# Linear attention in a perceiver kernel: inverse norms by GpSimd's power, one call a tile, in place of Newton steps on VectorE

## The chip, the cores and the metric

One core of one Trainium2 chip runs the whole kernel in one launch. The metric is the device time of that launch in microseconds (us), the median of several executions.

## The reference, cut to what matters

A Perceiver-like stack of two layers over x (32 batches of 32 tokens, 256 features): cross-attention to a context, linear attention, a mixture of experts, then a second cross-attention, a Mamba-2 scan and a feed-forward part, each added to x. The change lies in the first layer's linear attention, with 16 heads of 16 features:

```python
def _l2_normalize(x):
    n = jnp.linalg.norm(x, axis=-1, keepdims=True)
    return x / jnp.maximum(n, L2_EPS)          # L2_EPS = 1e-12
qkv = x @ W_qkv.T                              # x is layer-normed
q, k, v = ...                                  # split, then into 16 heads of 16
q = softplus(_l2_normalize(q)); k = softplus(_l2_normalize(k))
kv = einsum('bhnd,bhnc->bhdc', k, v) * scale
ksum = sum(k, axis=2) + EPS
norm = 1.0 / einsum('bhnd,bhd->bhn', q, ksum)
out = einsum('bhnd,bhdc,bhn->bhnc', q, kv, norm)
```

Each token so needs 16 inverse norms for its queries and 16 for its keys.

## The kernel before, in words

The 1024 tokens are 8 tiles of 128 (4 batches each), and the tiles go in 4 pairs. Every engine has its own program, written out by hand, and the engines wait for one another by semaphores that count steps in the order of the table ORDER (`linear_vector`, `linear_gpsimd`, `linear_scalar`, `linear_tensor` are those of this loop). A wait is `eng.wait_ge(*STEPS.after("name", p))`: until step "name" of pair p is done.

The linear attention of pair p runs interleaved with the cross-attention of pair p + 1 (`nxt`): three iterations of a loop, and a fourth, written out, without a next pair but with the first two up projections of the shared expert (`shared_up`). The parts that matter, with their lines in the profile:

- TensorE (`linear_tensor`): query and key projection of both tiles (`qk_0`, `qk_1`; matmuls stand under L1483, the helper `mm`), transposes of the next pair (L1496), value projection (`v`), then the next pair's query projection (`q`), its product with the key weights (`qk`) and its scores (`sc_0`, `sc_1`). Only then come the wait for `unit1` and `softplus`, the transposes of the queries (L1600) and the products `kv`, `ks`, `at`.
- ScalarE (`linear_scalar`), in this order: squares of tile j's queries and keys (L718, `square0`, `square1`), evacuation of the next pair's transposes (L681), value blocks of tile 0 (L726), query biases of the next pair (L687), exp of both tiles behind `unit0` and `unit1` (L734), evacuation of the next pair's `qk` (L692, L693), the logarithms that end softplus (L739), value blocks of tile 1 (L726).
- VectorE (`linear_vector`): sums of 16 squares to a 128x32 tile per j (L989, `ss`; the 32 columns are 16 heads of queries and 16 of keys of tile j of the pair), the clamp at 1e-24 (L991, both tiles in one 128x64 operation), a first guess of the inverse root by two integer operations (L995, L998), three Newton steps of three operations each (L1002, L1004, L1006), and the scaling of queries and keys by the inverse norms (L1009, `unit0`, `unit1`, each 128x512 from PSUM). Behind it in its queue: row maxima of the next pair's scores (L943), evacuations of the products, the normalisation and so on. So `unit0` and `unit1` are for tile 0 and tile 1 of the pair.
- GpSimd (`linear_gpsimd`, L591): the reciprocal standard deviation of three layer norms per iteration, each of 128x2 with the power operation against a constant tile of -0.5 (L451, behind L431 on VectorE and ahead of L438), and a copy of 128x512 (L599). Later stages have the same power on 128x4 (L645) and a multiply of 128x512 (L653).
- SyncE issues the loads of the next pair's context as its buffers come free.

Of the kernel before, what the change touches and what calls it, by code (L numbers as in the profile page):

```python
# [29 lines left out]
        square0 square1 vblk0_0 vblk0_1 vblk0_2 vblk0_3 sp_exp0 sp_exp1 softplus0 softplus1 vblk1_0 vblk1_1 vblk1_2  # L30
        vblk1_3 qt_evac xnT_C""",
    "linear_vector": """
        ss0 ss1 ss_max rn_half rn_y0 rn_yy0 rn_syy0 rn_y1 rn_yy1 rn_syy1 rn_y2 rn_yy2 rn_syy2 rn_y3 unit0 unit1
        kv_evac0_0 kv_evac0_1 den_mul den rden kv_evac1_0 kv_evac1_1 at_norm x_lin lnC_stats0 lnC_stats1 lnC_mean0
        lnC_mean1 lnC_var lnC_norm0 lnC_norm1 xm0 xm1""",
    "linear_gpsimd": """
        lnC_rstd xnT_all""",
    "routing_vector": """
        logits top tops tops_down down expert onehot gate_1p gate rank_oh over7 rank novf q7 oend q obase e7 base_oh
        etab_sum base etab_min etab_n t1 etab past t2 t3 tile slot1 slot2 slot""",  # L40
# [174 lines left out]
def perceiver_kernel(nc, I, out):  # L215
    fp32, i32, u32, u8 = mybir.dt.float32, mybir.dt.int32, mybir.dt.uint32, mybir.dt.uint8
    ALU, ACT, AX = mybir.AluOpType, mybir.ActivationFunctionType, mybir.AxisListType.X
    _, CONST = host_constants()
    ctx = ExitStack()
    with ctx:  # L220
# [25 lines left out]
        K = {k: const[:, a:a + n] for k, (a, n) in CONST.items()}  # L246
# [38 lines left out]
        xm, xnT_all = a12(NT, D), a12(2, TOK)  # L285
        lg, lg_top, gate = a12(NT, E), a12(NT), a12(NT)
        work1 = at[0]
        a1, at1 = region(work1)
# [9 lines left out]

        xn = [a1(D) for _ in range(2)]
        xnT = a1(2, PW)  # L300
        ss, rn, rt = a1(2, 32), a1(2, 32), a1(2, 32)
        fqk2 = a1(2, 512)
        fqk = [fqk2[:, j, :] for j in range(2)]
        vblk = [a1(2, BT, P) for _ in range(2)]
# [77 lines left out]
        def view(a, pat, **kw):  # L382
            return a.rearrange(pat, **kw)
# [65 lines left out]
        def layer_norm_gpsimd(pool, V, G, tag, p, scratch=LN):  # L449
            pool.wait_ge(*V.after(f"{tag}_var", p))  # L450
            nc.gpsimd.tensor_tensor(scratch[3], scratch[2], K["mhalf"][:, 0:2], ALU.pow).then_inc(G.done(f"{tag}_rstd"), 1)  # L451
# [133 lines left out]
        @block.gpsimd  # L585
        def _(pool):
            pool.sem_inc(GPX.sem, GPX.round())
            pool.sem_inc(GPL.sem, GPL.round())
            pool.sem_inc(GPB.sem, GPB.round())

            def linear_gpsimd(p, nxt):  # L591

                if nxt is not None:
                    layer_norm_gpsimd(pool, VEX, GPX, "lnA", nxt, LNX)
                if nxt is not None:
                    layer_norm_gpsimd(pool, VEB, GPB, "lnB", nxt, LNB)
                layer_norm_gpsimd(pool, VEL, GPL, "lnC", p)
                pool.wait_ge(*ACL.after("xnT_C", p))
                nc.gpsimd.tensor_copy(xnT_all[:, :, bass.ds(p * PW, PW)], xnT).then_inc(GPL.done("xnT_all"), 1)  # L599

            pool.wait_ge(const_in, 16)
            layer_norm_gpsimd(pool, VEX, GPX, "lnA", 0, LNX)
            layer_norm_gpsimd(pool, VEB, GPB, "lnB", 0, LNB)
            with pool.Fori(0, NPAIR - 1) as p:
                linear_gpsimd(p, p + 1)
            linear_gpsimd(NPAIR - 1, None)

            pool.wait_ge(zero_in, 32)
            pool.wait_ge(*RT.sem_value("slot"))
            pool.wait_ge(*SHA.sem_value(f"xm{NT - 1}"))  # L610
            for t in range(NT):
                pool.indirect_dma_start(out=tiles_dram, out_offset=bass.IndirectOffsetOnAxis(slot_i[:, t:t + 1].bitcast(i32), 0),  # L612
                                        in_=xm[:, t, :], in_offset=None).then_inc(scattered, 16)
            with pool.Fori(0, NR) as it:
                for r in range(RING):
                    pool.wait_ge(*VE2.after(f"y{r}", it))
                    pool.dma_start(ytiles_dram[bass.ds(it * (RING * P) + r * P, P), :], ey[r]).then_inc(y_out, 16)
            pool.wait_ge(y_out, 16 * E)
            n_over = pool.value_load(etab.bitcast(i32)[0:1, NOVF:NOVF + 1], min_val=0, max_val=NOVF)
            with pool.If(n_over > 0):  # L620
                with pool.Fori(0, NOVF) as i:
                    pool.wait_ge(*VEO.after("y", i))
                    pool.dma_start(ytiles_dram[bass.ds(i * P + E * P, P), :], ey[0]).then_inc(ovf_out, 16)
                pool.wait_ge(ovf_out, 16 * NOVF)
            pool.wait_ge(scattered, 16 * NT)
            for t in range(NT):
                pool.indirect_dma_start(out=yg[:, t, :], out_offset=None, in_=ytiles_dram,  # L627
                                        in_offset=bass.IndirectOffsetOnAxis(slot_i[:, t:t + 1].bitcast(i32), 0))\
                    .then_inc(gathered0 if t < 2 else gathered, 16)

            pool.sem_inc(GN3.sem, GN3.round())
            with pool.Fori(0, NPAIR) as p:
                layer_norm_gpsimd(pool, VN3, GN3, "ln", p)

            pool.wait_ge(weights5_in, 48)
            for n, (dst, src) in enumerate(((f_g, f_gi), (f_u, f_ui), (f_d, f_di))):
                nc.gpsimd.tensor_copy(dst, src.bitcast(i32)).then_inc(ints.done(f"int{n}"), 1)

            pool.sem_inc(GP4.sem, GP4.round())
            pool.sem_inc(GN4.sem, GN4.round())  # L640
            pool.sem_inc(GN5.sem, GN5.round())

            def norm_gpsimd(p):
                pool.wait_ge(*VN4.after("ln_var2", p))
                nc.gpsimd.tensor_tensor(view(LN4[3], "p a b -> p (a b)"), view(LN4[2], "p a b -> p (a b)"), K["mhalf"][:, 0:4],  # L645
                                        ALU.pow).then_inc(GN4.done("ln_rstd"), 1)

            def scan_gpsimd(p, nxt, prev):
                if prev is not None:
                    layer_norm_gpsimd(pool, VN5, GN5, "ln", prev)  # L650
                for j in range(2):
                    pool.wait_ge(*AC4.after(f"xs_evac{j}", p))
                    nc.gpsimd.tensor_tensor(view(xD[j], "p (h e) -> p h e", h=HM), view(xs4[j], "p (h e) -> p h e", h=HM),  # L653
                                            m_D.unsqueeze(2).broadcast_to((P, HM, HDM)), ALU.mult).then_inc(GP4.done(f"xD{j}"), 1)
                if nxt is not None:
                    norm_gpsimd(nxt)
                pool.wait_ge(*VE4.after("mean_square", p))
                nc.gpsimd.tensor_tensor(rms, ssq, K["mhalf"][:, 0:2], ALU.pow).then_inc(GP4.done("rms"), 1)

            norm_gpsimd(0)  # L660
            pool.wait_ge(*set4.sem_value("D"))
            scan_gpsimd(0, 1, None)
            with pool.Fori(1, NPAIR - 1) as p:
                scan_gpsimd(p, p + 1, p - 1)
            scan_gpsimd(NPAIR - 1, None, NPAIR - 2)
            layer_norm_gpsimd(pool, VN5, GN5, "ln", NPAIR - 1)
# [249 lines left out]
        def _(dve):  # L916
# [64 lines left out]
            def linear_vector(p, nxt):  # L981
# [5 lines left out]
                for j in range(2):  # L987
                    dve.wait_ge(*ACL.after(f"square{j}", p))
                    nc.vector.reduce_sum(ss[:, j, :], view(fqk[j], "p (a b) -> p a b", b=16), AX).then_inc(VEL.done(f"ss{j}"), 1)  # L989
                dve.wait_ge(*VEL.after("ss1", p))  # L990
                nc.vector.tensor_scalar_max(ss, ss, 1e-24).then_inc(VEL.done("ss_max"), 1)  # L991


                dve.wait_ge(*VEL.after("ss_max", p))
                nc.vector.tensor_scalar(rt.bitcast(i32), ss.bitcast(i32), 1, None, ALU.logical_shift_right)\  # L995
                    .then_inc(VEL.done("rn_half"), 1)
                dve.wait_ge(*VEL.after("rn_half", p))
                nc.vector.tensor_scalar(rn.bitcast(i32), rt.bitcast(i32), -1.0, float(0x5f3759df), ALU.mult, ALU.add)\  # L998
                    .then_inc(VEL.done("rn_y0"), 1)
                for n in range(3):  # L1000
                    dve.wait_ge(*VEL.after(f"rn_y{n}", p))
                    nc.vector.scalar_tensor_tensor(rt, rn, -0.5, rn, ALU.mult, ALU.mult).then_inc(VEL.done(f"rn_yy{n}"), 1)  # L1002
                    dve.wait_ge(*VEL.after(f"rn_yy{n}", p))
                    nc.vector.tensor_tensor(rt, rt, ss, ALU.mult).then_inc(VEL.done(f"rn_syy{n}"), 1)  # L1004
                    dve.wait_ge(*VEL.after(f"rn_syy{n}", p))
                    nc.vector.scalar_tensor_tensor(rn, rt, 1.5, rn, ALU.add, ALU.mult).then_inc(VEL.done(f"rn_y{n + 1}"), 1)  # L1006
                dve.wait_ge(*VEL.after("rn_y3", p))
                for j in range(2):
                    nc.vector.tensor_tensor(view(fqk[j], "p (a b) -> p a b", b=16), view(bank[5 + j], "p (a b) -> p a b", b=16),  # L1009
                                            rn[:, j, :].unsqueeze(2).broadcast_to((P, 32, 16)), ALU.mult)\  # L1010
                        .then_inc(VEL.done(f"unit{j}"), 1)
# [969 lines left out]
```

## Time and profile before

| | us |
|---|---|
| median of 3 runs | 710.78 |
| lowest, highest | 706.76, 714.53 |
| the profiled execution | 709.52 |
| its span, first to last instruction | 707.8 |

Mean granted TensorE clock: 0.94 of full speed. Rows of the profile name the engines PE (TensorE), PEld (its weight loads), DVE (VectorE), ACT (ScalarE), POOL (GpSimd) and SP (SyncE). A row of the timeline has start, busy time (of several instructions merged, xcount), engine, line, operation, output and input shape, and in square brackets how long the engine sat idle before it and what ended that. Times inside the trace count from the start of the span.

### The profile page before, as it was taken

How to read it: one execution, taken by the hardware profiler on the slowest of the kernel's cores; microseconds unless marked ns; L12 is line 12 of the kernel's file. 1: busy time of each engine (PE TensorE's matmuls, PEld its weight loads, DVE VectorE, ACT ScalarE, POOL GpSimd, SP SyncE). 2: the span in 40 equal slices, each digit the busy share in tenths (PEclk: the TensorE clock that was granted, in tenths of full speed). 3: DMA queues.
4: the chain of work that ended last, by engine and by line, in shares of the span. 5: the costliest groups of instructions: out<-in, count | busy, mean ns of one | idle time of the engine just before them, and what ended most of it. 6: DMA issues, size and time to landing. Idle time of an engine off the chain costs nothing.

```text
span 707.8 us, 11210 instructions
## 1 busy us (share of the span) xinstructions
PE 617.6 (87%) x3488; PEld 477.8 (68%) x3488; DVE 376.9 (53%) x1031; ACT 229.6 (32%) x553; POOL 64.7 (9%) x79
## 2 busy tenths in 40 slices
PE   4587978789899999779989989989978898999977
PEld 2254545455598899558768768768766777786866
DVE  2247576554321122338538538538558687787722
ACT  1151525234011111034334333334324362635412
POOL 0001010101300010500000002000001111020100
PEclk9689999989999999989999999999977799999989
DMA  9945189950359984261610610610000000000000
GB/s 256 280 110 151 40 239 383 302 151 10 110 169 308 344 280 160 68 215 33 169 57 7 180 35 0 180 43 1 1 1 0 0 1 16 0 0 15 0 15 15
DMA packets 53995, 76.91 MB, mean 109 GB/s; under 512 B 5413, under 2 KB 42630, under 8 KB 53966
## 3 DMA queue, kind: packets, MB, share of 16 engines
q1 hardware_dynamic: 52430, 72.37, 33.0%
q0 software_dynamic: 1536, 4.20, 1.7%
q8 instruction: 14, 0.23, 0.1%
q14 instruction: 15, 0.12, 0.1%
HBM read 68.39 MB, written 8.16 MB: 108 GB/s over the span
## 4 chain that ended last, share of the span: by engine, by line
PE 61%; issue 21%; DVE 9%; POOL 3%; ACT 3%; DMA 2%; POOLq 0%; DVEq 0%; SPq 0%; ACTq 0%
PE ps L1483 55%; PE ps L1788 2%; PE ps L1805 2%; POOL big L451 1%; PE ps L1496 1%; POOL big L627 1%; POOL expert_in L612 1%; DVE big L1425 1%; DVE big L1260 1%; DVE big L438 1%; PE ps L1913 1%; PE ps L1683 1%; DVE big L1442 1%; DMA big<-in_consts 1%; DVE big L1342 1%
## 5 line engine op out<-in xcount | busy, mean ns | idle before, releaser
L1483 PE MATMUL ps<-big 128*128 128x256 f32 (+17 forms) x2992 | 569.6, 371 | 38.6 <-DVE big L1260 6.5
L1483 PEld LDWEIGHTS ps<-big 128*128 128x128 f32 (+7 forms) x2992 | 418.5, 184 | 152.7 <-issue 65.5
L817 ACT ACTIVATE big<-ps,big 128x257 f32<-128x257 f32 x64 | 30.4, 476 | 76.9 <-DVE big L1284 43.8
L1169 DVE TENSOR_TENSOR big<-big,ps 128x512 f32<-128x512 f32 x16 | 11.0, 688 | 68.1 <-ACT big L782 68.1
L1496 PE MATMUL ps<-big 128*128 128x128 f32 x80 | 16.6, 340 | 32.7 <-DVE big L438 25.4
L451 POOL TENSOR_TENSOR big<-big 128x2 f32<-128x2 f32 x20 | 14.3, 716 | 297.9 <-DVE big L431 292.9
L1279 DVE TENSOR_REDUCE big<-ps 128x1 f32<-128x257 f32 x64 | 27.1, 423 | 21.5 <-PE ps L1483 21.5
L1496 PEld LDWEIGHTS ps<-big 128*128 128x128 f32 x80 | 10.8, 166 | 39.6 <-DVE big L438 22.9
L681 ACT COPY big<-ps 128x512 f32<-128x512 f32 x20 | 11.7, 587 | 72.6 <-PE ps L1496 72.6
L1373 DVE SCALAR_TENSOR_TENSOR big<-big 128x256 f32<-128x256 f32 x72 | 29.3, 478 | 1.2 <-ACT big L865 1.2
L1293 DVE SCALAR_TENSOR_TENSOR big<-big,ps 128x192 f32<-128x192 f32 x64 | 26.5, 414 | 4.5 <-PE ps L1483 3.8
L778 ACT COPY big<-ps 128x256 f32<-128x256 f32 x16 | 6.0, 373 | 66.4 <-PE ps L1683 66.4
L1301 DVE COPY big<-ps 128x256 f32<-128x256 f32 x64 | 26.8, 418 | 1.0 <-PE ps L1805 1.0
L1788 PE MATMUL ps<-big 128*128 128x128 f32 x128 | 25.2, 278 | 1.1 <-DVE big L1286 1.1
L1805 PE MATMUL ps<-big 128*128 128x128 f32 x128 | 24.6, 273 | 1.4 <-DVE big L1293 1.4
L821 ACT COPY big<-ps 128x256 f32<-128x256 f32 x64 | 23.3, 364 | 4.3 <-PE ps L1788 4.0
L1286 DVE TENSOR_SCALAR big<-big 128x257 f32<-128x257 f32 x64 | 22.8, 357 | 2.3
L1260 DVE TENSOR_SCALAR big<-ps 64x512 f32<-64x512 f32 x16 | 10.2, 678 | 25.3 <-PE ps L1483 25.3
L1788 PEld LDWEIGHTS ps<-big 128*128 128x128 f32 x128 | 16.8, 141 | 9.2 <-DVE big L1286 3.9
L653 POOL TENSOR_TENSOR big<-big 128x512 f32<-128x512 f32 x8 | 11.9, 1508 | 109.3 <-ACT big L896 109.3
L438 DVE TENSOR_SCALAR big<-big 128x256 f32 (+1 forms) x40 | 16.3, 449 | 8.6 <-POOL big L451 8.3
L1306 DVE TENSOR_TENSOR big<-ps,big 128x256 f32<-128x256 f32 x8 | 3.4, 425 | 31.9 <-PE ps L1483 31.9
(175 smaller groups left out, 520.7 us busy)
## 6 DMA issues: line engine op xcount, KB each, us to landing
big<-in_e_gu SPq DMA_DIRECT2D x16, 1024.0 KB, 7.3
big<-in_ctx_N SPq DMA_DIRECT2D x16, 768.0 KB
big<-in_ctx_T SPq DMA_DIRECT2D x16, 514.0 KB
big<-in_e_dn SPq DMA_DIRECT2D x16, 512.0 KB, 8.6
big<-in_ctx_T SPq DMA_DIRECT2D x16, 257.0 KB
big<-in_ctx_last SPq DMA_DIRECT2D x8, 384.0 KB
expert_in<-big SPq DMA_DIRECT2D x1, 2944.0 KB, 19.4
big<-expert_in SPq DMA_DIRECT2D x16, 128.0 KB, 6.3
```

The costliest lines, as they stand in the source:

```text
L438: nc.vector.tensor_scalar(dst(j), src(j), mv[:, j, 0:1], rstd[:, j:j + 1], ALU.subtract, ALU.mult).then_inc(V.done(f"{tag}_norm{j}"), 1)
L817: nc.scalar.activation(pr3[s % 4], bank[s % 2][:, 0:KEYS], ACT.Exp, bias=nmx3[:, s % 4:s % 4 + 1], accum_out=sm3[:, s % 4:s % 4 + 1]).then ...
L821: nc.scalar.copy(view(pT3[s % 2], "p a b -> p (a b)"), bank[2 + s % 2][:, 0:2 * P])\
L1279: nc.vector.reduce_max(nmx3[:, s % 4:s % 4 + 1], bank[s % 2][:, 0:KEYS], AX, negate=True)\
L1286: nc.vector.tensor_scalar_mul(pr3[u % 4], pr3[u % 4], rs3[:, u % 4:u % 4 + 1]).then_inc(VE3.done(f"norm{u}"), 1)
L1293: nc.vector.scalar_tensor_tensor(op3[u % 2][:, 0:DC], cLb[b // BT][:, b % BT, :], pr3[u % 4][:, KEYS - 1:KEYS], bank[4 + u % 2][:, 0:DC], ...
L1301: nc.vector.tensor_copy(oT3[:, b // BT, :, 4 * g:4 * g + 4, b % BT * S:(b % BT + 1) * S], view(bank[6 + u % 2][:, 0:2 * P], "p (c h s) -> ...
L1373: nc.vector.scalar_tensor_tensor(view(cv[:, c, :], "p (b s) -> p b s", s=S), xp[:, c, :, k:k + S], m_conv[:, c, k:k + 1], view(cv[:, c, :] ...
L1483: return nc.tensor.matmul(o, l, r, start=first, stop=last)
L1496: last = nc.tensor.transpose(bk[:, k * PW + j * P:k * PW + (j + 1) * P], rows[j][:, k * P:(k + 1) * P], ident)
L1788: last = nc.tensor.transpose(bank[2 + u % 2][:, c * P:(c + 1) * P], pr3[u % 4][:, c * P:(c + 1) * P], ident)
L1805: last = nc.tensor.transpose(bank[6 + u % 2][:, c * P:(c + 1) * P], op3[u % 2][:, c * P:(c + 1) * P], ident)
```

## The change

The eleven VectorE operations that work out the inverse norms (L995 to L1006) go. The clamp is made for tile 0 and tile 1 separately, each right behind its own sum (`ss_max0`, `ss_max1`, 128x32). GpSimd raises each clamped tile to the power -0.5 (`rnorm0`, `rnorm1`, 128x32 each), in its program between the rstd of `lnA` and that of `lnB` of the next pair. VectorE's scaling of tile j waits for `rnorm{j}`. The scratch tile rt goes.

```diff
--- before.py
+++ after.py
@@ -30,11 +30,11 @@
         square0 square1 vblk0_0 vblk0_1 vblk0_2 vblk0_3 sp_exp0 sp_exp1 softplus0 softplus1 vblk1_0 vblk1_1 vblk1_2
         vblk1_3 qt_evac xnT_C""",
     "linear_vector": """
-        ss0 ss1 ss_max rn_half rn_y0 rn_yy0 rn_syy0 rn_y1 rn_yy1 rn_syy1 rn_y2 rn_yy2 rn_syy2 rn_y3 unit0 unit1
+        ss0 ss_max0 ss1 ss_max1 unit0 unit1
         kv_evac0_0 kv_evac0_1 den_mul den rden kv_evac1_0 kv_evac1_1 at_norm x_lin lnC_stats0 lnC_stats1 lnC_mean0
         lnC_mean1 lnC_var lnC_norm0 lnC_norm1 xm0 xm1""",
     "linear_gpsimd": """
-        lnC_rstd xnT_all""",
+        rnorm0 rnorm1 lnC_rstd xnT_all""",
     "routing_vector": """
         logits top tops tops_down down expert onehot gate_1p gate rank_oh over7 rank novf q7 oend q obase e7 base_oh
         etab_sum base etab_min etab_n t1 etab past t2 t3 tile slot1 slot2 slot""",
@@ -298,7 +298,7 @@
 
         xn = [a1(D) for _ in range(2)]
         xnT = a1(2, PW)
-        ss, rn, rt = a1(2, 32), a1(2, 32), a1(2, 32)
+        ss, rn = a1(2, 32), a1(2, 32)
         fqk2 = a1(2, 512)
         fqk = [fqk2[:, j, :] for j in range(2)]
         vblk = [a1(2, BT, P) for _ in range(2)]
@@ -592,6 +592,9 @@
 
                 if nxt is not None:
                     layer_norm_gpsimd(pool, VEX, GPX, "lnA", nxt, LNX)
+                for j in range(2):
+                    pool.wait_ge(*VEL.after(f"ss_max{j}", p))
+                    nc.gpsimd.tensor_tensor(rn[:, j, :], ss[:, j, :], K["mhalf"][:, 0:32], ALU.pow).then_inc(GPL.done(f"rnorm{j}"), 1)
                 if nxt is not None:
                     layer_norm_gpsimd(pool, VEB, GPB, "lnB", nxt, LNB)
                 layer_norm_gpsimd(pool, VEL, GPL, "lnC", p)
@@ -987,25 +990,10 @@
                 for j in range(2):
                     dve.wait_ge(*ACL.after(f"square{j}", p))
                     nc.vector.reduce_sum(ss[:, j, :], view(fqk[j], "p (a b) -> p a b", b=16), AX).then_inc(VEL.done(f"ss{j}"), 1)
-                dve.wait_ge(*VEL.after("ss1", p))
-                nc.vector.tensor_scalar_max(ss, ss, 1e-24).then_inc(VEL.done("ss_max"), 1)
-
-
-                dve.wait_ge(*VEL.after("ss_max", p))
-                nc.vector.tensor_scalar(rt.bitcast(i32), ss.bitcast(i32), 1, None, ALU.logical_shift_right)\
-                    .then_inc(VEL.done("rn_half"), 1)
-                dve.wait_ge(*VEL.after("rn_half", p))
-                nc.vector.tensor_scalar(rn.bitcast(i32), rt.bitcast(i32), -1.0, float(0x5f3759df), ALU.mult, ALU.add)\
-                    .then_inc(VEL.done("rn_y0"), 1)
-                for n in range(3):
-                    dve.wait_ge(*VEL.after(f"rn_y{n}", p))
-                    nc.vector.scalar_tensor_tensor(rt, rn, -0.5, rn, ALU.mult, ALU.mult).then_inc(VEL.done(f"rn_yy{n}"), 1)
-                    dve.wait_ge(*VEL.after(f"rn_yy{n}", p))
-                    nc.vector.tensor_tensor(rt, rt, ss, ALU.mult).then_inc(VEL.done(f"rn_syy{n}"), 1)
-                    dve.wait_ge(*VEL.after(f"rn_syy{n}", p))
-                    nc.vector.scalar_tensor_tensor(rn, rt, 1.5, rn, ALU.add, ALU.mult).then_inc(VEL.done(f"rn_y{n + 1}"), 1)
-                dve.wait_ge(*VEL.after("rn_y3", p))
-                for j in range(2):
+                    dve.wait_ge(*VEL.after(f"ss{j}", p))
+                    nc.vector.tensor_scalar_max(ss[:, j, :], ss[:, j, :], 1e-24).then_inc(VEL.done(f"ss_max{j}"), 1)
+                for j in range(2):
+                    dve.wait_ge(*GPL.after(f"rnorm{j}", p))
                     nc.vector.tensor_tensor(view(fqk[j], "p (a b) -> p a b", b=16), view(bank[5 + j], "p (a b) -> p a b", b=16),
                                             rn[:, j, :].unsqueeze(2).broadcast_to((P, 32, 16)), ALU.mult)\
                         .then_inc(VEL.done(f"unit{j}"), 1)
```

## Rows read from the trace of the kernel before

**Rows 1.** The page, parts 1 (busy us, share, instructions) and 4 (the chain).
```profile
PE 617.6 (87%) x3488; PEld 477.8 (68%) x3488; DVE 376.9 (53%) x1031; ACT 229.6 (32%) x553; POOL 64.7 (9%) x79
...
PE 61%; issue 21%; DVE 9%; POOL 3%; ACT 3%; DMA 2%; POOLq 0%; DVEq 0%; SPq 0%; ACTq 0%
```

**Rows 2.** Windows: length, then busy us (instructions) by engine, clock, DMA.
```profile
69.00:100.00 31.00, 24.83 (x173) 15.40 (x172) 20.53 (x57) 11.80 (x31) 2.73 (x4) 0.94 0.42 110
```

**Rows 3.** Timeline, VectorE, second iteration: start us, busy us, then the operation [idle before].
```profile
72.60 0.69 DVE L989 TENSOR_REDUCE big<-big 128x32 f32<-128x512 f32 x1 [0.89 <-ACT big L718]
74.31 0.69 DVE L989 TENSOR_REDUCE big<-big 128x32 f32<-128x512 f32 x1 [1.03 <-ACT big L718]
75.03 0.19 DVE L991 TENSOR_SCALAR big<-big 128x64 f32<-128x64 f32 x1
...
77.80 0.23 DVE L1006 SCALAR_TENSOR_TENSOR big<-big 128x64 f32<-128x64 f32 x1
78.06 1.29 DVE L1009 TENSOR_TENSOR big<-ps,big 128x512 f32<-128x512 f32 x2
```

**Rows 4.** Timeline, ScalarE, the same iteration.
```profile
77.58 0.84 ACT L687 ACTIVATE big<-ps,big 128x256 f32<-128x256 f32 x2 [0.16 <-PE ps L1483]
78.78 1.23 ACT L734 ACTIVATE big<-big 128x512 f32<-128x512 f32 x2 [0.36 <-DVE big L1009]
80.51 0.38 ACT L692 ACTIVATE big<-ps 128x256 f32<-128x256 f32 x1 [0.50 <-PE ps L1483]
```

**Rows 5.** Timeline, TensorE, the same iteration.
```profile
78.47 2.00 PE L1483 MATMUL ps<-big 128*128 128x256 f32 x8 [0.93 <-ACT big L687]
81.29 1.95 PE L1483 MATMUL ps<-big 128*32 128x257 f32 x32 [0.82 <-ACT big L693]
83.17 0.66 PE L1600 MATMUL ps<-big 128*128 128x128 f32 x4
...
97.92 1.92 PE L1496 MATMUL ps<-big 128*128 128x128 f32 x8 [3.80 <-DVE big L438]
```

**Rows 6.** Three GpSimd lines by source: ns min/median/max of one instruction.
```profile
L451 POOL TENSOR_TENSOR big<-big x20: 694/696/776, 5.3 to 682.8; 128x2 f32<-128x2 f32 x20
...
L645 POOL TENSOR_TENSOR big<-big x4: 1007/1009/1010, 488.7 to 633.2; 128x4 f32<-128x4 f32 x4
...
L653 POOL TENSOR_TENSOR big<-big x8: 1477/1487/1548, 541.5 to 662.6; 128x512 f32<-128x512 f32 x8
```

**Rows 7.** Timeline, all engines: the hand-over from GpSimd to VectorE.
```profile
70.24 0.69 POOL L451 TENSOR_TENSOR big<-big 128x2 f32<-128x2 f32 x1
...
70.97 0.73 DVE L438 TENSOR_SCALAR big<-big 128x256 f32 x2 [0.81 <-POOL big L451]
...
95.91 0.17 DVE L431 TENSOR_SCALAR big<-big 128x2 f32<-128x2 f32 x1
...
96.16 0.69 POOL L451 TENSOR_TENSOR big<-big 128x2 f32<-128x2 f32 x1 [25.22 <-DVE big L431]
```

**Rows 8.** Timeline, all engines, of the last iteration.
```profile
134.25 0.69 DVE L989 TENSOR_REDUCE big<-big 128x32 f32<-128x512 f32 x1 [3.93 <-ACT big L718]
...
139.71 1.29 DVE L1009 TENSOR_TENSOR big<-ps,big 128x512 f32<-128x512 f32 x2
...
141.57 1.32 ACT L739 ACTIVATE big<-big 128x512 f32<-128x512 f32 x2
...
143.73 0.60 PE L1600 MATMUL ps<-big 128*128 128x128 f32 x4
```

**Rows 9.** Windows around TensorE's idle stretch: the granted clock stands behind POOL.
```profile
99.00:102.00 3.00, 3.00 (x7) 1.57 (x7) 1.93 (x7) 0.89 (x2) 1.26 (x2) 0.50 1.06 247
...
103.00:104.00 1.00, 1.00 (x4) 0.45 (x3) 0.54 (x1) 0.43 (x1) 0.00 (x0) 1.00 1.23 334
```

**Rows 10.** Timeline, TensorE, start-up: scores of the first two tiles.
```profile
16.46 1.08 PE L1483 MATMUL ps<-big 128*32 128x257 f32 x16 [0.74 <-ACT big L693]
21.23 1.94 PE L1483 MATMUL ps<-big 128*32 128x257 f32 x16 [3.69 <-DMA big<-in_ctx_last]
```

## The prediction, made before the changed kernel ran

> **What bounds the kernel now.** I read the page first: its busy shares, then the chain of work that ended last. TensorE is busy 87% of the span, VectorE 53%, GpSimd 9%, and of the chain 61% is TensorE, 9% VectorE [rows 1]. These are averages over stages, and the change touches only the four iterations of the linear-attention loop between about 38 and 156 us. In the second one (the stretch from 69 to 100 us, one period) TensorE is busy 24.83 us of 31 and VectorE 20.53 [rows 2]: neither is full, the loop is a chain of hand-overs. So the question is whether the norms lie on that chain, and that is read from the timelines of that iteration, engine by engine.
>
> VectorE sums the squares of the pair's first tile at 72.60 and of its second at 74.31, then runs the clamp, two integer operations and nine Newton operations from 75.03 to 78.03, and then the two scalings ("unit0", "unit1", 0.69 us each) that end at 78.06 + 1.29 = 79.35 [rows 3]. ScalarE takes both exps from 78.78, ending at 80.01, and then waits 0.50 us for TensorE before it can evacuate the query-key projection of the next pair at 80.51 [rows 4]. That evacuation is next in ScalarE's written order behind the exp of the second tile, and TensorE's scores of the next pair start behind it at 81.29; behind them come the transposes at 83.17 without a gap [rows 5]. The reader is to see that the scalings are late by nothing: 0.50 us of slack separates them from the chain, which runs over TensorE's projection. The second thing to see is that work of the next pair stands in ScalarE's queue behind the scaling of this one.
>
> **What goes.** Eleven VectorE instructions go per iteration, all that stand between the clamp of 75.03 and the scalings, the last at 77.80 (0.19 to 0.23 us each, some 2.8 us from 75.23 to 78.03 [rows 3]). Were the norms free, exp could start earlier, but ScalarE is busy with other work until 78.42 and the evacuation still waits for TensorE until 80.51. The gain is therefore zero: the work that hides it is TensorE's projection, which depends on nothing here. The clamp becomes two operations; the first stands in the wait for the squares of the second tile (1.03 us idle before 74.31 [rows 3]) and costs nothing.
>
> **What comes: two GpSimd powers of 128x32 per iteration, in series.** The trace has no power of this width. It has twenty of 2 columns, 696 ns in the median (0.69 in the timeline [rows 7]), and four of 4 columns, 1009 ns [rows 6]. From 2 to 4 columns is 1009 - 696 = 313 ns, 157 ns a column, and 383 ns fixed. At 32 columns: 383 + 32 x 157 = 5.4 us (an estimate, extrapolated eightfold). The bounds: 0.70 us if width costs nothing, and 11.1 us (32 x 348 ns) if the 2-column time is all per column. I take 5.39, since the only two widths of this very operation give it. A multiply of 512 columns takes 1487 ns [rows 6], so it is the power itself and not reading two operands that would cost 157 ns a column. In the sentences that follow the Trainium skill is weighed, and the sum does without them. The GPSIMD Engine Reference (3.1, cycle accounting) puts a two-input tensor operation at about 2.6 cycles an element at 1.2 GHz, which for 30 more columns is an estimated 0.07 us and makes the power 0.76 us; the 512-column multiply agrees with it, the step between the two powers does not. By it the change would be the rival "cheap power" below.
>
> **The new chain, iteration from 72.60.** The first tile's sum ends 73.29, its clamp (at most 0.19, started 0.03 behind) 73.51. From a VectorE result to GpSimd's start I take 0.08 us (95.91 + 0.17 = 96.08, then 96.16 [rows 7]); from GpSimd's end to VectorE's start it is 0.04 (70.24 + 0.69 = 70.93, then 70.97 [rows 7]). Power 0 runs 73.59 to 78.98, power 1 at once behind it to 84.37. GpSimd has nothing else to do there: the next pair's first rstd is ahead of them in its queue and done at 70.93, the second starts only at 96.16 [rows 7]. unit1 runs 84.41 to 85.10, against 79.35: 5.75 us later. It uses up ScalarE's 0.50 us, so the evacuation, the scores, softplus and all behind them come 5.25 us later. With X for one power this is 2X - 5.53; it is zero up to X = 2.77 us. Queued behind the waiting VectorE instruction are the row maxima of the next pair, which need the delayed scores anyway. DMA loads for the next pair get more time, not less; they were not what the iteration waited for.
>
> Last iteration: first sum at 134.25, so unit1 ends at 146.75 against 139.71 + 1.29 = 141.00. Softplus ended 142.89 and TensorE, busy with the shared experts' first products, came to the transposes at 143.73 [rows 8]: 0.84 us of slack. Delay 2X - 5.87 = 4.9 us. Without a clock effect: 3 x 5.25 + 4.9 = 20.65 us.
>
> **The clock.** TensorE now idles only 0.82 us ahead of the scores [rows 5]. With the change it idles from 80.47 to 86.53, 6.1 us. In the same iteration it idles 3.80 us before 97.92 [rows 5], and after that the granted clock is 0.50 (1.2 GHz) from 99 to 102, and 1.00 again from 103 [rows 9]; it was back about 4.2 us after work had resumed. In the start-up the scores of one tile (16 matmuls) took 1.08 us, and the same after a 3.69 us wait 1.94 [rows 10]. So I expect the lower level behind the new gap too: half of 4.2 us, 2.1 us, is lost in each iteration, for TensorE runs without a pause from the scores on. The bounds are 0 and, if it lasts two such stretches, 4.2. In the last iteration the gap is 4.9 us and the same holds. 4 x 2.1 = 8.4 us.
>
> **Sum.** 20.65 + 8.4 = 29.05 us. What follows the loop is the router and experts, started by its end, so the delay goes through one to one. The profiled execution took 709.52 us (span 707.8), 0.2% below the median of 710.78: 709.5 + 29.1 = 738.6 us.
>
> **Rivals.**
> - Cheap power, the other side: one power takes at most 2.77 us (2.94 in the last iteration). Then the scalings wait inside the time that TensorE's projection sets, nothing moves, and the time is 709.5, no change. For it: other GpSimd operations grow by only about 2 ns a column (the 512-column multiply). Against it: 157 ns a column between the two powers. It decides at X = 2.77. This also answers whether "faster" can be: the 2.8 us that VectorE loses are in no place on the chain.
> - Powers of 5.4 us, but the clock stays up: 709.5 + 20.65 = 730.2. For it: not every gap is followed by the lower level, that of 0.82 us before 81.29 was not. Against: the gaps of 3.80 and 3.69 us, both shorter than the new one, were.
> - Dear power, 11.1 us: 3 x (22.28 - 5.53) + (22.28 - 5.87) + 8.4 = 75.1, so 784.6. Against it: the 4-column power would then take 1.39 us and took 1.01.
> - In between, X from 2.8 to 4.4, as if several columns overlapped in a longer loop: 710 to 722 and a little clock loss.
>
> **Chances and range.** Forecast 0.66; clock stays up 0.12; between 0.04; cheap 0.12; dear 0.06. The forecast's own spread is 726 to 750: 0.3 us on X moves the sum by 8 x 0.3 = 2.4 us, and the clock's bounds by 8. I reach down to 718 (into "between") and up to 758; what is left out is the cheap case and the dear one, not quite 2 in 10. About 1%, 7 us, is what a measurement of this kernel can tell from no change. Faster by over 1%: 0.01; within 1%: 0.13; slower: 0.86.
>
> **What would show each step.** In the new profile: eight powers of 128x32 on GpSimd at about 5.4 us each, the second of each pair directly behind the first; a VectorE wait for GpSimd of some 8 us before each first scaling and about 5 us ahead of the second; ScalarE's evacuation of the query-key product waiting for its own queue and no longer for TensorE; TensorE idle some 6 us ahead of the scores, with a granted clock of 0.5 behind it; a loop iteration of about 38 us in place of 31. After the loop no stage should differ in length. The prediction is wrong if the powers take under 2.8 us (no change), or over 7 (above the range), or if the gap costs no clock.

## The result, and the profile after

| | median, us | runs | ratio to before, 95% interval |
|---|---|---|---|
| before | 708.37 | 6 (705.58 to 714.53) | |
| after | 740.54 | 6 (734.68 to 742.84) | 1.0429 (1.0387 to 1.0471) |

The changed kernel is 32.2 us, 4.3%, slower. Its profiled execution took 742.09 us, its span is 740.4 us; the kernel before had 707.8, so the two profiles differ by 32.6 us.

The page of the changed kernel, parts 1 and 4:

```profile
PE 628.4 (85%) x3488; PEld 482.7 (65%) x3488; DVE 368.3 (50%) x991; ACT 230.2 (31%) x553; POOL 107.7 (15%) x87
...
PE 62%; issue 15%; DVE 10%; POOL 6%; ACT 3%; DMA 3%; POOLq 0%; SPq 0%; DVEq 0%; ACTq 0%
PE ps L1471 55%; POOL big L597 4%; PE ps L1776 2%; DMA big<-expert_in 2%; PE ps L1793 2%; PE ps L1484 1%; DVE big L1413 1%; POOL big L630 1%; POOL big L451 1%; DVE big L1248 1%; DMA big<-in_consts 1%; DVE big L1430 1%; DVE big L438 1%; DVE 
```

Against [rows 1] GpSimd has 43 us more, VectorE 8.6 us less, and in the chain that ended last GpSimd went from 3% to 6%; L597, the new power, alone holds 4%. Where an engine of low load doubles its share of the chain, it has become a place where the others wait. The lines of the two powers (the view by source; ns min/median/max, then who waited for them, us and times):

```profile
L597 POOL TENSOR_TENSOR big<-big x8: 5416/5417/5419, 41.6 to 163.2; 128x32 f32<-128x32 f32 x8
...
  DVE big L997: 34.0, 8
```

Eight powers of 5.42 us, and VectorE's scalings waited 34 us for them. One looped iteration in the timeline of all engines (the counterparts are [rows 3 to 5]):

```profile
79.05 0.69 DVE L992 TENSOR_REDUCE big<-big 128x32 f32<-128x512 f32 x1 [0.25 <-ACT big L721]
...
79.77 0.18 DVE L994 TENSOR_SCALAR big<-big 128x32 f32<-128x32 f32 x1
...
80.03 10.80 POOL L597 TENSOR_TENSOR big<-big 128x32 f32<-128x32 f32 x2 [2.00 <-DVE big L994]
...
84.03 0.84 ACT L690 ACTIVATE big<-ps,big 128x256 f32<-128x256 f32 x2 [0.16 <-PE ps L1471]
...
84.93 2.00 PE L1471 MATMUL ps<-big 128*128 128x256 f32 x8 [0.93 <-ACT big L690]
85.48 0.69 DVE L997 TENSOR_TENSOR big<-ps,big 128x512 f32<-128x512 f32 x1 [3.81 <-POOL big L597]
...
90.86 0.69 DVE L997 TENSOR_TENSOR big<-ps,big 128x512 f32<-128x512 f32 x1 [4.69 <-POOL big L597]
91.59 0.63 ACT L737 ACTIVATE big<-big 128x512 f32<-128x512 f32 x1 [4.75 <-DVE big L997]
92.12 0.37 ACT L695 ACTIVATE big<-ps 128x256 f32<-128x256 f32 x1
...
92.89 3.65 PE L1471 MATMUL ps<-big 128*32 128x257 f32 x32 [5.96 <-ACT big L696]
```

The reader is to see two things in the brackets: VectorE's waits, 3.81 and 4.69 us, are for GpSimd and are new; and ScalarE's evacuation at 92.12 has no wait of its own any more ([rows 4] has 0.50 us for TensorE), since it starts when the exp of 91.59 lets it. It stands behind that exp only by ScalarE's written order. TensorE's 0.82 us [rows 5] have become 5.96.

The chain through this iteration (merged, in order of time: start us, us, what) goes through both powers, one scaling, the evacuation and the scores:

```profile
80.03 1.73 POOL big L597
...
85.41 5.43 POOL big L597
90.86 0.70 DVE big L997
...
92.39 0.38 ACT big L696
...
92.89 3.65 PE ps L1471 x32
```

And the granted clock in windows (length; busy us of PE, PEld, DVE, ACT, POOL; clock; DMA), in the second and in the third iteration:

```profile
90.00:92.00 2.00, 0.00 (x0) 0.00 (x0) 0.69 (x1) 0.41 (x1) 0.83 (x1) 0.72 0.00 0
...
93.00:97.00 4.00, 4.00 (x35) 1.81 (x36) 0.82 (x2) 2.92 (x8) 0.00 (x0) 0.50 0.00 0
97.00:98.00 1.00, 1.00 (x5) 0.74 (x4) 0.03 (x1) 0.93 (x3) 0.00 (x0) 0.65 0.00 0
98.00:99.00 1.00, 1.00 (x4) 0.52 (x3) 0.39 (x1) 0.21 (x1) 0.00 (x0) 1.00 0.00 0
...
132.00:138.00 6.00, 6.00 (x32) 2.96 (x25) 1.54 (x3) 2.83 (x9) 0.00 (x0) 0.50 1.06 378
```

Behind the new gap TensorE is busy all the time at 0.50 (1.2 GHz), for some 5 us in the second iteration and some 8 in the third. In [rows 9] this was so only at the iteration's other end; there it is still so in the changed kernel (3.79 us of gap before 111.80, 0.50 from 112 to 114).

Where the 32.6 us are, from the timelines' starts (first sum of squares, next one, and so on; "to the scores" is from that sum to the start of the next pair's scores, in the last iteration to the queries' transposes):

| stretch | before | after | difference | of it to the scores |
|---|---|---|---|---|
| start to first sum | 41.57 | 40.61 | -0.96 | |
| iteration 1 | 31.03 | 38.44 | 7.41 | 5.14 (8.70 to 13.84) |
| iteration 2 | 30.87 | 37.76 | 6.89 | 5.15 (8.69 to 13.84) |
| iteration 3 | 30.78 | 39.98 | 9.20 | 5.15 (8.69 to 13.84) |
| last, to the final layer norm's power | 19.67 | 26.92 | 7.25 | 4.45 (9.48 to 13.93) |
| router, to the first scatter | 19.91 | 19.88 | -0.03 | |
| experts, to the second layer's first norm | 126.68 | 128.83 | 2.15 | |
| the rest | 407.29 | 407.98 | 0.69 | |

The four iterations carry 30.75 us: 19.9 up to the scores and 10.9 behind them. The 2.15 us in the experts are no effect of the change as far as it can be told: the same code took 124.5 to 129.0 us there in the profiles of the experiments.

### The profile page after: what moved, and what is told of

Read it like the earlier page. It is cut to its first block, busy times and chain, and to the rows that moved or that the text cites. A ratio compares the mean times of both kernels' runs of the same rounds, so it can differ in the third digit from the quotient of the medians.

```text
span 740.4 us, 11160 instructions
## 1 busy us (share of the span) xinstructions
PE 628.4 (85%) x3488; PEld 482.7 (65%) x3488; DVE 368.3 (50%) x991; ACT 230.2 (31%) x553; POOL 107.7 (15%) x87
## 4 chain that ended last, share of the span: by engine, by line
PE 62%; issue 15%; DVE 10%; POOL 6%; ACT 3%; DMA 3%; POOLq 0%; SPq 0%; DVEq 0%; ACTq 0%
PE ps L1471 55%; POOL big L597 4%; PE ps L1776 2%; DMA big<-expert_in 2%; PE ps L1793 2%; PE ps L1484 1%; DVE big L1413 1%; POOL big L630 1%; POOL big L451 1%; DVE big L1248 1%; DMA big<-in_consts 1%; DVE big L1430 1%; DVE big L438 1%; DVE big L1330 1%; PE ps L1901 1%
## 5 line engine op out<-in xcount | busy, mean ns | idle before, releaser
L1471 PE MATMUL ps<-big 128*128 128x256 f32 (+17 forms) x2992 | 579.8, 381 | 55.1 <-ACT big L696 18.6
L597 POOL TENSOR_TENSOR big<-big 128x32 f32<-128x32 f32 x8 | 43.2, 5417 | 11.5 <-DVE big L994 11.5
L1267 DVE TENSOR_REDUCE big<-ps 128x1 f32<-128x257 f32 x64 | 27.1, 423 | 23.7 <-PE ps L1471 23.7
L620 POOL DMA_DIRECT2D expert_out<-big x16 | 8.7, 546 | 95.9 <-DVE big L1162 95.9
```

The source lines that it names most:

```text
L597: nc.gpsimd.tensor_tensor(rn[:, j, :], ss[:, j, :], K["mhalf"][:, 0:32], ALU.pow).then_inc(GPL.done(f"rnorm{j}"), 1)
L1267: nc.vector.reduce_max(nmx3[:, s % 4:s % 4 + 1], bank[s % 2][:, 0:KEYS], AX, negate=True)\
L1471: return nc.tensor.matmul(o, l, r, start=first, stop=last)
```

## The experiments

Theory: two powers of 32 columns in series end later than the slack allows, the next pair's scores queue behind them through ScalarE, and TensorE's gap then costs clock. Rivals: the cost of a hand-over to GpSimd, whatever the width; contention of GpSimd's work with VectorE; and no clock effect.

**Width: 8, 16 and 24 columns.** The columns without a power keep a constant.

```diff
+            nc.vector.memset(rn, 0.8).then_inc(setup.done("rn_const"), 1)
...
-nc.gpsimd.tensor_tensor(rn[:, j, :], ss[:, j, :], K["mhalf"][:, 0:32], ALU.pow)...
+nc.gpsimd.tensor_tensor(rn[:, j, 0:8], ss[:, j, 0:8], K["mhalf"][:, 0:8], ALU.pow)...
```

> GpSimd's power on 8 of the 32 columns of each tile; the other 24 columns keep a constant 0.8 in place of an inverse norm. If the cost is the power's width on the chain (0.38 us plus 0.157 us a column, two in series, slack up to 2.77 us each): each power 1.64 us, no delay, the time of the kernel before (within 0.5%), ScalarE's evacuation of the query-key product again released by TensorE. If it is the hand-over to GpSimd and back, or GpSimd's presence beside VectorE, whatever the width: most of the 4.3% stays.

> As the one on 8 columns, with 16. Width theory: 2.90 us a power, right at the knee, 0.3 us of delay an iteration, so 0 to +0.3% of before, no gap ahead of the scores and no lower clock there. Hand-over theory: about +4%.

> With 24 columns. Width theory: 4.15 us a power, 2.8 us of delay in each looped iteration and 2.4 in the last, 10.8 us together; the gap ahead of the scores is 3.6 us, near those of 3.7 and 3.8 us behind which the clock fell, so 6 to 8 us more if it falls here too: +1.5% without, +2.4% with. Hand-over theory: about +4%.

Measured: 1.0017 (0.9983 to 1.0051), 1.0034 (0.9998 to 1.007) and 1.0247 (1.0142 to 1.0352) of before. The powers by source, of the three kernels in turn:

```profile
L597 POOL TENSOR_TENSOR big<-big x8: 1633/1634/1635, 39.4 to 133.9; 128x8 f32<-128x8 f32 x8
```

```profile
L597 POOL TENSOR_TENSOR big<-big x8: 2895/2896/2898, 39.9 to 135.5; 128x16 f32<-128x16 f32 x8
```

```profile
L597 POOL TENSOR_TENSOR big<-big x8: 4154/4155/4157, 41.6 to 149.0; 128x24 f32<-128x24 f32 x8
```

With 5417 ns at 32 columns the step is 1259 to 1262 ns for each 8 columns: 157.6 ns a column and 374 ns fixed, straight over the whole range. With 16 columns TensorE waited 0.92 us ahead of the scores and the looped iterations took 31.03, 30.87 and 30.78 us, those of before to the hundredth: the time begins to rise between 2.9 and 4.2 us a power. (The scores' wait was 0.10 us longer than before; behind the old gap the eight matmuls of 128x512 took 4.77 us in the second iteration and not 4.89.) With 24 they took 34.18, 34.18 and 34.94. The hand-over rival falls.

Of the 3.31 us that the second iteration of the 24-column kernel is longer, 2.62 are the chain (scores 11.31 us behind the sum, against 8.69). TensorE's rows at the new gap of the second and of the third iteration, then the clock at the new and at the old gap of the second, and behind the new gap of the third:

```profile
86.10 1.95 PE L1472 MATMUL ps<-big 128*32 128x257 f32 x32 [3.35 <-ACT big L696]
...
120.28 2.08 PE L1472 MATMUL ps<-big 128*32 128x257 f32 x32 [3.37 <-ACT big L696]
122.29 1.12 PE L1589 MATMUL ps<-big 128*128 128x128 f32 x4
123.20 3.83 PE L1472 MATMUL ps<-big 128*128 128x512 f32 x8
```

```profile
86.00:88.00 2.00, 1.90 (x33) 0.99 (x33) 0.43 (x1) 2.00 (x5) 0.00 (x0) 1.00 0.00 0
...
104.00:106.00 2.00, 2.00 (x6) 1.13 (x5) 1.67 (x7) 1.05 (x2) 0.50 (x1) 0.50 1.05 246
...
122.00:125.00 3.00, 3.00 (x13) 1.68 (x8) 0.43 (x1) 2.19 (x8) 0.00 (x0) 0.50 1.02 382
```

Behind the gap of 3.35 us the clock stayed up and the scores took their 1.95 us; the same holds for the first iteration (3.33 us). In the third it fell behind a gap of 3.37 us: the transposes took 1.12 us in place of 0.66, the eight matmuls behind them 3.83 in place of 2.75. In the second iteration the lower level came at the old gap and held longer (some 6.8 us of the iteration at the lower level, against 3.7 before, an estimate from the mean clock of the iteration, 0.90 and 0.94).

**Multiply in place of the power**, same tiles (`ALU.pow` becomes `ALU.mult`; the factor is no inverse norm then).

> The changed kernel with GpSimd's multiply in place of its power on the same 128x32 tiles (the scaling factor is then the sum of squares times -0.5, not an inverse norm). If the power's arithmetic costs the 157 ns a column: a multiply of 32 columns takes 0.45 to 0.5 us (0.4 fixed and 2.1 ns a column by the 512-column multiply), nothing is late, time of before within 0.5%. If reading and writing 32 columns on GpSimd or the waits were dear: +1% or more.

Measured: 0.9985 (0.9948 to 1.0021).

```profile
L597 POOL TENSOR_TENSOR big<-big x8: 240/242/243, 42.7 to 137.4; 128x32 f32<-128x32 f32 x8
```

A 22nd of the power's time. It was also half of what I had expected: my fixed part came from the power's line and does not hold for the multiply. So the width costs by the power's arithmetic, not by the operands.

**One power of 64 columns** for both tiles.

```diff
-for j in range(2):
-    pool.wait_ge(*VEL.after(f"ss_max{j}", p))
-    nc.gpsimd.tensor_tensor(rn[:, j, :], ss[:, j, :], K["mhalf"][:, 0:32], ALU.pow)...
+pool.wait_ge(*VEL.after("ss_max1", p))
+nc.gpsimd.tensor_tensor(view(rn, "p a b -> p (a b)"), view(ss, "p a b -> p (a b)"), K["mhalf"][:, 0:64],
+                        ALU.pow)...
```

> The changed kernel with one power of 128x64 for both tiles in place of two of 128x32. Width theory: 0.38 + 64 x 0.157 = 10.4 us; it starts behind the second clamp, 1.7 us later than the first power did, and saves one fixed part, so the second scaling ends about 2 us later (the two scalings then run one after the other): looped iterations about 2 us longer than the changed kernel's, +5.0 to +5.6% of before. If the cost were per call: about +2 to +3%.

Measured: 1.0528 (1.0473 to 1.0584); the power 10.52 us; looped iterations 40.43, 41.66 and 41.11 us, 2.3 us more on the mean than the changed kernel's. As expected: calls are not the cost.

**One tile by the power, the other by Newton steps** (its eleven operations on 32 columns, between `ss_max1` and the scalings; tile 1 is scaled and its exp taken first).

> The changed kernel, but only the first tile's norms by GpSimd's power and the second's by Newton steps on VectorE meanwhile (11 operations on 32 columns), the second tile scaled first. If two powers in series are what runs over the slack: one power ends at about the place where the old Newton chain ended, the time is that of before within 0.5%. If any use of GpSimd here delays: +2% or more.

Measured: 1.001 (0.9978 to 1.0042). VectorE's scalings of the second iteration in the timeline:

```profile
76.47 0.69 DVE L1014 TENSOR_TENSOR big<-ps,big 128x512 f32<-128x512 f32 x1
77.78 0.69 DVE L1014 TENSOR_TENSOR big<-ps,big 128x512 f32<-128x512 f32 x1 [0.62 <-POOL big L597]
```

The sum of tile 0 started at 71.35, so the last scaling ends 7.12 us behind it, against 6.75 before and 12.50 in the changed kernel; the 0.37 us lie inside ScalarE's slack. Each power is as long as in the changed kernel: only the second in series was too much.

**Powers beside the Newton steps, unused.** The kernel before with the two powers added, into a tile of their own.

> The kernel before, with its Newton steps, and GpSimd's two powers of 128x32 an iteration beside them, whose results nobody uses. If the cost is only in the waiting: no change (within 0.5%). If GpSimd's 10.8 us of work take something from VectorE or hold up GpSimd's own later steps: slower, by as much of the 4.3% as is due to that.

Measured: 0.9995 (0.9963 to 1.0027), with 10.80 us of powers in each iteration; the second looped one took 30.86 us. GpSimd's powers cost the loop nothing here beside VectorE's work; the contention rival falls.

**One Newton step of three** (`range(3)` becomes `range(1)`).

> The kernel before with one Newton step in place of three: six VectorE operations of 0.23 us fewer per iteration, two of the three refinements left out. If VectorE's chain had slack and its work is hidden: no change (within 0.5%). If VectorE's 1.5 us are on the chain: up to 6 us, 0.9% faster.

Measured: 0.9997 (0.9969 to 1.0024), iterations 30.99, 30.84 and 30.78 us. Six of the eleven operations that the change takes from VectorE were worth nothing there.

**ScalarE's order.** The evacuation of the next pair's product ahead of the exps:

```diff
                 if nxt is not None:
                     queries(nxt)
+                    queries_keys(nxt)
                 for j in range(2):
                     act.wait_ge(*VEL.after(f"unit{j}", p))
...
-                if nxt is not None:
-                    queries_keys(nxt)
```

> The changed kernel with ScalarE's evacuation of the next pair's query-key product moved ahead of the two exps. If a good part of the cost is that the next pair's scores queue behind the late exp: the scores start at their old place (some 0.8 us behind the product) and TensorE waits only behind them, for softplus, some 3 to 4 us, so 1 to 2 us an iteration come back, about +3.4% of before. If the queue order has no part in it: +4.3%. In the last iteration nothing changes in either case.

Measured: 1.0438 (1.0401 to 1.0475), no gain that the times show, so this expectation failed. TensorE in the second iteration:

```profile
86.58 1.95 PE L1470 MATMUL ps<-big 128*32 128x257 f32 x32 [0.82 <-ACT big L696]
91.71 1.30 PE L1587 MATMUL ps<-big 128*128 128x128 f32 x4 [3.19 <-ACT big L741]
92.81 5.04 PE L1470 MATMUL ps<-big 128*128 128x512 f32 x8
```

```profile
91.70:97.00 5.30, 5.29 (x10) 2.79 (x11) 1.23 (x2) 3.41 (x10) 0.00 (x0) 0.50 0.00 0
```

The scores were back at their old place (0.82 us behind the product), as expected. But the gap moved behind them, and the queries' transposes and what follows ran at the lower level: the 8 matmuls of 128x512 took 5.04 us, against 2.91 in the changed kernel. In the second iteration the transposes start 13.83 us behind the first sum (91.71 - 77.88), against 17.42 in the changed kernel (96.47 - 79.05), so 3.6 us came back up to there; behind them the iteration takes 23.7 us against 20.3, so 3.4 us were lost again. In its profile the three looped iterations took 112.7 us against the changed kernel's 116.2, so 1.2 us each may have come back; the times do not settle it. So ScalarE's order decides which work stands behind the gap, but it is not shown to make the change dear: with the new order TensorE waits for softplus, which needs the late scaling itself, and the time is the same within its interval.

**Work in the gap.** To keep the clock up without touching the chain, matmuls whose results are not used go between the product and the scores:

```diff
-            def scores(p):
+            def scores(p, fill=0):
...
                 last.then_inc(PEX.done("qk"), 1)
+                for _ in range(fill):
+                    mm(bank[0], wqkv[:, 0, 0:P], wqkv[:, 0, 0:512])
...
-                    scores(nxt)
+                    scores(nxt, 12)
```

> The changed kernel with twelve matmuls of 128x512 more in TensorE's gap between the query-key product and the scores of the next pair, in the three looped iterations; their results are not used. If 2.1 us an iteration are lost to the lower granted clock behind the gap: the clock stays at 1.0, the scores take 1.95 us and not 3.65, the time falls by 6 to 8 us against the changed kernel, to about +3.3% of before. If the clock is no cause, or if the work in the gap costs as much as it saves: +4.3% or more.

Measured: 1.0493 (1.0407 to 1.058), a miss by my own size: each of these matmuls runs as two, the twelve took 10.5 us in place of some 5, and the iterations took 41 us. Then with six:

> As the one with twelve matmuls in the gap, with six: each of them turned out as two of 0.43 us, so that twelve took 10.5 us and ran 4.4 us past the gap, and six take about 5.2 us of its 5.96. Clock theory: granted clock 1.00 behind the gap, scores 1.95 us, the looped iterations 36.2 us each against 38.4, 37.8 and 40.0 in the changed kernel's profile, together some 7.5 us less, so +3.2% of before. If the clock is no cause: periods as in the changed kernel, +4.3%.

Measured: 1.0303 (1.0249 to 1.0356), where the changed kernel has 1.0429.

```profile
82.52 7.15 PE L1471 MATMUL ps<-big 128*128 128x256 f32 x20 [0.93 <-ACT big L690]
90.48 1.95 PE L1471 MATMUL ps<-big 128*32 128x257 f32 x32 [0.81 <-ACT big L696]
92.36 0.66 PE L1590 MATMUL ps<-big 128*128 128x128 f32 x4
```

```profile
92.00:96.00 4.00, 4.00 (x25) 2.54 (x18) 2.22 (x5) 2.39 (x8) 0.00 (x0) 1.00 0.00 0
```

The scores start 13.84 us behind the sum (90.48 - 76.64), as in the changed kernel, and take 1.95 us and not 3.65. The looped iterations took 35.49, 36.51 and 36.71 us, together 7.5 us less, the number expected. The chain up to the scores is the same in both kernels (13.84 us in each looped iteration), so this difference is the clock's alone. Behind the scores the three iterations take 67.2 us together, against 74.7 in the changed kernel and 66.6 before. No run put work into the last iteration's gap of 4.28 us.

**The same in the kernel before**, at its own gap: matmuls without use ahead of the transposes at the end of an iteration (four of 128x512, three in the start-up, two in the last iteration).

```diff
+            def fill(bk, n):
+                for _ in range(n):
+                    mm(bk, wqkv[:, 0, 0:P], wqkv[:, 0, 0:512])
...
                 if nxt is not None:
                     project_values(nxt)
+                    fill(bank[1], 4)
+                else:
+                    fill(bank[7], 2)
...
             project_values(0)
+            fill(bank[1], 3)
```

> The kernel before (Newton steps on VectorE) with matmuls whose results nobody uses in TensorE's idle stretch at the end of each iteration (four of 128x512 in the 3.80 us gap, three in the start-up's 3.24 us, two in the last iteration's 1.75 us). If the lower clock behind such gaps costs half of the 3.7 us it lasts in each looped iteration, whoever makes the gap: iterations 29.0 us against 30.87, and with the start-up (2 us) and the last gap (2 to 3 us) some 8 to 10 us less, -1.1 to -1.4%. If the clock theory is wrong or the fillers get in the way of the transposes behind them: no change or slower.

Measured: 0.9889 (0.9841 to 0.9936), 701.82 us against 708.55.

```profile
88.19 5.44 PE L1483 MATMUL ps<-big 128*128 128x256 f32 x16 [0.30 <-ACT big L706]
93.99 1.57 PE L1496 MATMUL ps<-big 128*128 128x128 f32 x8 [0.36 <-DVE big L438]
95.58 3.69 PE L1483 MATMUL ps<-big 128*128 128x512 f32 x8
```

```profile
69.00:100.00 31.00, 28.24 (x189) 17.00 (x188) 20.97 (x59) 12.62 (x32) 2.74 (x4) 1.00 0.46 125
```

The gap of 3.80 us is 0.36, the clock 1.00 over the whole iteration (0.94 in [rows 2]), and the iterations took 29.90, 29.52 and 29.14 us. This version is faster than both kernels, by work that computes nothing.

## Why the prediction was right, and which term it had too small

- **The power's time.** 5.39 us worked out from widths 2 and 4, 5.42 measured; the line holds from 8 to 64 columns. The rule of the Trainium skill (GPSIMD Engine Reference, 3.1) that I set against it, 2.6 cycles an element at 1.2 GHz, so an estimated 2.2 ns, would have given an estimated 0.76 us. The multiply is near it and the power is not: from 32 to 512 columns the multiply grows from 242 to 1487 ns, 2.6 ns a column, the power by 157.6. The closer agreement that the prediction found for the 512-column multiply comes out only with the power's fixed part ((1487 - 383) / 512 = 2.2 ns); its own fixed part is some 160 ns (242 - 32 x 2.6).
- **The chain.** The second scaling was to end 5.75 us later and does: 12.50 us behind the first sum (91.55 - 79.05) against 6.75. The scores were to come 5.25 us later and come 5.15 later, for ScalarE starts the evacuation 0.10 us before the exp ahead of it ends (92.12 against 91.59 + 0.63); in the last iteration 4.9 was forecast and 4.45 measured. Sum 19.9 against 20.65.
- **No delay up to 2.77 us a power.** With 2.90 us a power the scores came 0.10 us later (0.92 against 0.82 us of wait) and the time did not move; with 4.16 us it was 2.5%.
- **Nothing gained on VectorE.** Shown for six of the eleven operations by the kernel with one Newton step.
- **The clock.** This is the term of the sum that was mis-sized: forecast 2.1 us an iteration, 8.4 in all; measured 10.9, what the iterations are longer by behind the scores: 2.3, 1.7, 4.1 and 2.8. The mechanism is shown by the six fillers. The size came from the old gap, and its stretch was misread too, for these two windows of the kernel before say that the clock was still up when work resumed at 97.92:

```profile
98.00:99.00 1.00, 0.95 (x6) 0.60 (x6) 0.93 (x4) 0.29 (x1) 0.22 (x1) 0.88 1.03 310
...
102.00:103.00 1.00, 1.00 (x3) 0.38 (x2) 0.74 (x2) 0.16 (x1) 0.04 (x1) 0.91 1.10 328
```

By the two means it was at 0.50 from about 98.8 to 102.2, 3.4 us and not 4.2, and half of that would have made the term 6.8 us in all. Behind the new gap it was different: the clock fell at about 90.9, while TensorE was still idle, and was back at 97.7, 6.8 us later, of which 4.8 fell on work; in the third iteration some 8 did. So an old stretch was taken for the new one, and that it was taken too long hid part of the error. The argument from the gaps' lengths was loose as well: in the 24-column kernel gaps of 3.33 and 3.35 us were not followed by the lower level and one of 3.37 was, and 3.19 us in the reordered kernel were followed by over 5 us of it.

- **One sign was written wrongly.** I named 8 us as VectorE's wait before the first scaling. The sum of the prediction itself has it at 3.8 (clamp of the second tile at 75.2, first power's end at 78.98), and 3.81 was measured. No term of the sum rests on it.
- **After the loop** the router kept its length to 0.03 us. The 738.6 us forecast stand against 740.54. The nearness is in part luck: the chain, taken 0.75 us too long, stands against the clock, taken 2.5 us too cheap, and the sum started from a profile 1.15 us above the median of all runs of before.

## What to carry to other kernels

Before a step goes to a slower engine, read its cost per column from two widths of the same operation in the trace, and compare the sum of the calls in series with the slack at the place where the result is needed, not with the busy time that is saved: here 2.8 us of a half-idle engine were given up for 10.8 us in series with 5.5 us of room. Ask next what stands behind the waiting instruction in the queue of each engine that waits: in the changed kernel that carried the delay to the next pair's scores. But do not expect a new order alone to give it back, as the same work waits for the late result elsewhere: here it moved the gap, and the time did not change beyond its interval. And price a new gap on TensorE as the gap and the slow stretch behind it: of 30.8 us lost in the loop about a third was clock (10.9).

## What the runs showed of the hardware that I had not expected

- GpSimd's power is a straight line in the width within 0.7%, with no gain from longer rows: 1634, 2896, 4155, 5417 and 10524 ns at 8, 16, 24, 32 and 64 columns. The spans can be trusted here: the two powers start 5.38 us apart (80.03 and 85.41 in the chain), and so do the two scalings that they release (85.48 and 90.86). The Trainium skill (Perfetto Trace Analysis, GPSIMD Engine Instruction) advises to time GpSimd by the spacing of starts and not by the reported duration; by it the power is 5.38 us, and the reported 5.42 differs from that by 0.04.
- The length of a gap alone does not tell whether the granted clock falls behind it (3.33 and 3.35 us: no, 3.37 us in the same kernel: yes; 3.19 us in another kernel: yes), and the busy stretch at 0.50 had different lengths behind equal gaps of 5.96 us in one execution, some 5 and some 8 us. What decides it stays open here.
- Matmuls without any use, put into the gaps of 3.80 us and into those of the start-up and the last iteration, made the kernel before 1.1% faster.
